# First rows of x loaded during the weight setup, rotary angles moved to GpSimd, weight splits reordered

**Profile.** The page is one execution under the profiler, slowest core; times in us unless marked ns, Lnnn a source line. Parts: engine busy times, 40 slices in busy tenths (PEclk is TensorE's granted clock), DMA queues, the critical chain, the costliest instruction groups (busy, mean ns, idle before and its releaser), DMA issues. The chain is left out here.

```text
span 2949.7 us, 86195 instructions
## 1 busy us (share of the span) xinstructions
PE 2696.9 (91%) x27500; PEld 1815.7 (62%) x27500; DVE 2101.2 (71%) x5517; ACT 2092.3 (71%) x5577; POOL 1230.3 (42%) x1737
## 2 busy tenths in 40 slices
PE   1778787799999999999999999999999999999997
PEld 1444444366666666666666666666666666666663
DVE  5666676567777777777777777777777777777764
ACT  4545555377777777777777777777777777777772
POOL 4010101244444445555554554444445555555422
PEclk7889898899999999999999999999999999999998
DMA  5545555533333334433333434333334433333324
GB/s 181 185 148 181 181 182 190 208 119 126 123 117 120 129 127 151 146 122 127 118 127 121 161 119 158 118 118 124 125 117 160 146 126 123 120 129 117 119 87 139
DMA packets 116658, 408.20 MB, mean 138 GB/s; under 512 B 16338, under 2 KB 41234, under 8 KB 83090
## 3 DMA queue, kind: packets, MB, share of 16 engines
q0 software_dynamic: 38720, 273.17, 27.2%
q1 hardware_dynamic: 77906, 134.63, 13.9%
HBM read 352.17 MB, written 47.19 MB: 135 GB/s over the span
## 5 line engine op out<-in xcount | busy, mean ns | idle before, releaser
L1172 DVE SCALAR_TENSOR_TENSOR PH<-SS,st,PH 128x544 f16<-128x544 f32 x512 | 475.6, 929 | 1.2 <-ACT PH L1106 1.2
L1159 DVE COPY SS<-SN 128x32 f32<-128x32 f32 x512 | 177.0, 346 | 391.9 <-PE bank L100 371.2
L1106 ACT ACTIVATE PH<-SS,st 128x544 f16<-128x544 f32 x512 | 382.5, 747 | 74.4 <-DVE st L1168 68.4
L98 PE MATMUL bank<-PT,KV 128*128 128x128 f16 x2048 | 370.2, 220 | 33.9 <-ACT PT L1113 33.9
L1064 ACT ACTIVATE SS<-SS,st 128x544 f32<-128x544 f32 x512 | 388.5, 759 | 0.1
L1160 DVE CUSTOM_DVE_ANT_0 SS<-bank,MK,mnew 128x512 f32<-128x512 f32 x512 | 380.8, 744 | 0.3 <-issue 0.3
L99 PE MATMUL bank<-PT,KV 128*128 128x128 f16 x2048 | 369.5, 219 | 0.0
L100 PE MATMUL bank<-PT,KV 128*128 128x128 f16 x2048 | 369.5, 219 | 0.0
L1319 PEld LDWEIGHTS bank<-ident,PH 128*128 128x128 f16 x4096 | 293.2, 98 | 123.4 <-DVE PH L1172 3.1
L1112 ACT ACTIVATE PT<-bank 128x512 f32<-128x512 f32 x512 | 302.9, 592 | 78.7 <-PE bank L1320 78.5
L1319 PE MATMUL bank<-ident,PH 128*128 128x128 f16 x4096 | 341.3, 219 | 2.1 <-DVE PH L1172 2.1
(11 more groups left out here) (279 smaller groups left out, 7600.3 us busy)
## 6 DMA issues: line engine op xcount, KB each, us to landing
bg_raw<-in_bulk SPq DMA_DIRECT2D x75, 512.0 KB, 4.2
w_split<-bg_split SPq DMA_DIRECT2D x80, 256.0 KB
W<-w_split SPq DMA_DIRECT2D x40, 512.0 KB, 6.0
kv_split<-bg_split SPq DMA_DIRECT2D x128, 128.0 KB
VN<-VH SPq DMA_DIRECT2D x256, 32.0 KB, 1.8
YT<-in_x SPq DMA_DIRECT2D x5, 1024.0 KB, 6.3
x_rows<-X SPq DMA_DIRECT2D x4, 1024.0 KB, 4.3
KV<-kv_split,ic POOLq DMA_INDIRECT x256, 5.9
```

The costliest lines, as they stand in the source:

```text
L98: pe.matmul(psum, left(0), right(0), start=first, stop=False, skip_group_check=True)
L1106: act.activation(PH[:, j % 2, 0, :], SS[:, j % 2, :], ACT.Copy, scale=st[:, j % 2, 4:5]).then_inc(s["ph_hi"], 1)
L1172: dve.scalar_tensor_tensor(PH[:, j % 2, 1, :], SS[:, j % 2, :], st[:, j % 2, 4:5], PH[:, j % 2, 0, :], ALU.mult, ALU.subtract).then_inc(s[ ...
```

**Timings so far.**

| what | value |
|---|---|
| time, median of 3 runs (lowest to highest) | 2958.99 us (2953.11 to 2961.53) |
| the profiled execution: its time, its span | 2951.49 us, 2949.7 us |
| busy share of the span: TensorE, VectorE, ScalarE, GpSimd | 91%, 71%, 71%, 42% |
| mean granted TensorE clock (1 is full speed) | 0.972 |
| 0 to 25 us: busy TensorE, VectorE, ScalarE, GpSimd | 0.00, 7.06, 4.77, 19.14 us; DMA 272 GB/s |
| 25 to 50 us | 5.66, 15.58, 20.71, 11.87 us; DMA 148 GB/s |
| 50 to 75 us | 3.74, 16.26, 8.97, 4.89 us; DMA 116 GB/s |
| 75 to 100 us | 16.52, 14.88, 9.50, 4.72 us; DMA 117 GB/s |

**Reference program.**

```python
x = x + L0_ffn(L0_cond(x, ids0, W0), A, B, Wr, br)          # W0[ids0] per sequence, then 8 gated rank-16 adapters
x = x + L1_ffn(L1_cond(x, ids1, W1, b1, A1, B1), up, down, perm)   # linear + adapter, permuted 16-head gelu ffn
x = x + L2_ffn(L2_cond(x, W2c, ids0), W, b, Wq, Wk, A, Bm)
x = x + L3_ffn(L3_cond(x, Wq, Wk, Wv, Wo, ..., block_table, cache_seqlens), lora_A, lora_B, W, bias, lora_weights)

# in L3_cond
inv_freq = 1.0 / THETA ** (arange(0, D, 2) / D)
pos = cache_seqlens[:, None] + arange(seqlen)[None, :]
freqs = pos[..., None] * inv_freq
cos, sin = jnp.cos(freqs), jnp.sin(freqs)
q, k = rope(q), rope(k)          # [t1*cos - t2*sin, t2*cos + t1*sin]
```

**Patch.**

- The loads are put in a new order: four small constants (`head`), the first three weights, the other small constants, the other weights, and then the first 512 rows of `x`, into the buffer `YT`, which now is allocated beside the weights. `early_layers` no longer loads them.
- Engines wait at first for `head` alone. GpSimd starts the gathers of `W1R` before it zeroes `BD0` and `BD2`.
- ScalarE and VectorE split five weights before `W1R`, then the others, and `BD0` and `BD2` come last.
- VectorE only computes the product of position and frequency, into `sin`. The reduction by 2 pi is done by GpSimd in `early_layers`, in eight passes over 128x1024 float32 during the first group, after the products that read the adapter rows `BG` (the scratch is in the same memory) and before ScalarE writes `QS` there.
- The absolute value (VectorE) and the two sine passes (ScalarE) stand at the start of `attention`.
- GpSimd's loop over groups starts at 1, the first group being written ahead of it.

```diff
--- before.py
+++ after.py
@@ -83,6 +83,7 @@
...
             "len": keep("seqlen", [P, NB], F32),
+            "halfpi": keep("halfpi", [P, 1], F32),
             "kvidx": keep("kvidx", [P, HP, NB], I32),
...
@@ -116,7 +117,7 @@
...
             "idx1": sb("idx1", [U * R, NT], I32), "ids": sb("ids", [1, NB], I32),
-            "hmask": sb("hmask", [U * R, P], F32),
+            "hmask": sb("hmask", [U * R, P], F32), "YT": sb("YT", [P, 2, KC, U * P], F16),
         }
...
@@ -161,20 +162,17 @@
...
         freq = sb("freq", [P, HD // 2], F32)
-        halfpi = sb("halfpi", [P, 1], F32)
-
-        ang, turns, rest, rest2 = (W1R[:, i, 0:NT * HD // 2].rearrange("p (t f) -> p t f", t=NT) for i in range(4))
-
-        small_in = sem("small_in")
+
+        small_in, first_in = sem("small_in"), sem("first_in")
         raw_in = [sem(f"raw_in{i}") for i in range(RS)]
...
         w1_hi, w1_lo, w1_t, w1_out = sem("w1_hi"), sem("w1_lo"), sem("w1_t"), sem("w1_out")
-        bt_out, angle, trig = sem("bt_out"), sem("angle"), sem("trig")
-
-        small = [(res["identf"], a["c_ident"]), (iota, a["c_iota"]), (pmod, a["c_pmod"]),
-                 (condi, a["cond_rep"]), (permi, a["perm_cols"]), (id1, a["adapter_rep"]),
+        bt_out, trig = sem("bt_out"), sem("trig")
+
+        head = [(permi, a["perm_cols"]), (condi, a["cond_rep"]), (pmod, a["c_pmod"]), (res["identf"], a["c_ident"])]
+        small = [(iota, a["c_iota"]), (id1, a["adapter_rep"]),
                  (pgi, a["page_rep"]), (leni, a["len_rep"]), (posi, a["pos_rep"]),
...
@@ -188,27 +186,37 @@
...
             def _(sp):
-                for dst, src in small:
-                    sp.dma_start(dst[...], src).then_inc(small_in, 16)
-                for n, (src, _, cols, _) in enumerate(plan):
+                def load(n):
+                    src, _, cols, _ = plan[n]
                     if n >= RS:
...
                     sp.dma_start(raw[:, n % RS, 0:cols], a[src]).then_inc(raw_in[n % RS], 16)
+
+                for dst, src in head:
+                    sp.dma_start(dst[...], src).then_inc(first_in, 16)
+                for n in range(RS):
+                    load(n)
+                for dst, src in small:
+                    sp.dma_start(dst[...], src).then_inc(small_in, 16)
+                for n in range(RS, len(plan)):
+                    load(n)
+                sp.dma_start(w["YT"][:, :, :, :].rearrange("p h c t -> p (h c t)").bitcast(F32).rearrange("p (u d) -> p u d", u=U),
+                             a["x"][0:U * P, :].rearrange("(u p) d -> p u d", p=P)).then_inc(bt_out, 16)
 
...
                                  BT1[:, c, :, :].rearrange("p h n -> p (h n)")).then_inc(bt_out, 16)
-                sp.wait_ge(bt_out, 16 * KC)
+                sp.wait_ge(bt_out, 16 * KC + 16)
 
...
             def _(pool):
-                pool.memset(w["BD0"][:, :, :, :], 0.0).then_inc(zeroed, 1)
-                pool.memset(w["BD2"][:, :, :, :], 0.0).then_inc(zeroed, 1)
-                pool.wait_ge(small_in, 16 * len(small))
+                pool.wait_ge(first_in, 16 * len(head))
                 for c in range(KC):
...
                                             bass.IndirectOffsetOnAxis(permi[:, c:c + 1], 0)).then_inc(gath1, 16)
+                pool.memset(w["BD0"][:, :, :, :], 0.0).then_inc(zeroed, 1)
+                pool.memset(w["BD2"][:, :, :, :], 0.0).then_inc(zeroed, 1)
                 pool.wait_ge(rows_ready, 1)
...
@@ -216,7 +224,7 @@
...
             def _(act):
-                act.wait_ge(small_in, 16 * len(small))
+                act.wait_ge(first_in, 16 * len(head))
                 act.activation(res["ident"][:, :], res["identf"][:, :], ACT.Copy).then_inc(trig, 1)
...
@@ -231,16 +239,16 @@
...
 
-                for n in range(3):
+                for n in range(5):
                     split(n)
...
                 act.activation(w["bias1"][:, :], W1R[:, :, 2 * D], ACT.Copy).then_inc(w1_hi, 1)
-                split(3)
+                split(5)
                 for n in range(2 * KC):
                     w1_evac(n)
-                for n in (4, 5):
+                for n in range(6, len(plan)):
                     split(n)
...
@@ -249,34 +257,15 @@
...
                         act.activation(w[name][q, 0, :, q], G[q, :, layer, :], ACT.Copy).then_inc(bd_hi, 1)
-                for n in range(6, len(plan)):
-                    split(n)
-
-                act.wait_ge(angle, 9)
-                act.activation(res["sin"][:, :, :], rest[:, :, :], ACT.Sin).then_inc(trig, 1)
-                act.activation(res["cos"][:, :, :], rest2[:, :, :], ACT.Sin, bias=halfpi[:, 0:1],
-                               scale=-1.0).then_inc(trig, 1)
 
...
             def _(dve):
-                dve.wait_ge(small_in, 16 * len(small))
+                dve.wait_ge(first_in, 16 * len(head))
                 dve.tensor_copy(condf[:, :], condi[:, :]).then_inc(ints, 1)
...
                 dve.tensor_copy(permf[:, :], permi[:, :]).then_inc(ints, 1)
-                dve.tensor_copy(id1f[:, :], id1[:, :]).then_inc(ints, 1)
-                dve.tensor_copy(pgf[:, :], pgi[:, :]).then_inc(ints, 1)
-                dve.tensor_copy(res["len"][:, :], leni[:, :]).then_inc(ints, 1)
-                dve.tensor_copy(posf[:, :], posi[:, :]).then_inc(ints, 1)
-                dve.wait_ge(ints, 6)
-                dve.tensor_scalar(w["idx1"][:, :], id1f[:, :], float(R), pmod[0:U * R, 1:2], ALU.mult, ALU.add).then_inc(ints, 1)
-                for hp in range(HP):
-                    dve.tensor_scalar(pgh[:, hp, :], pgf[:, :], float(RP), float(hp * PAGES * RP), ALU.mult, ALU.add).then_inc(ints, 1)
-                dve.wait_ge(ints, 7 + HP)
-                dve.tensor_scalar(res["kvidx"][:, :, :], pgh[:, :, :], pmod[:, 2:3], None, ALU.add).then_inc(ints, 1)
-                for c in range(KC):
-
-                    dve.tensor_scalar(w["OH"][:, c, :], iota[:, :], permf[:, c:c + 1], None, ALU.is_equal).then_inc(ints, 1)
+                dve.memset(res["halfpi"][:, :], float(np.pi / 2)).then_inc(ints, 1)
 
...
@@ -284,13 +273,33 @@
...
 
-                for n in range(3):
+                for n in range(2):
+                    split(n)
+                dve.wait_ge(small_in, 16 * len(small))
+                dve.tensor_copy(id1f[:, :], id1[:, :]).then_inc(ints, 1)
+                dve.tensor_copy(pgf[:, :], pgi[:, :]).then_inc(ints, 1)
+                dve.tensor_copy(res["len"][:, :], leni[:, :]).then_inc(ints, 1)
+                dve.tensor_copy(posf[:, :], posi[:, :]).then_inc(ints, 1)
+                dve.wait_ge(ints, 7)
+                dve.tensor_scalar(posf2[:, :], posf[:, :], pmod[:, 0:1], None, ALU.add).then_inc(ints, 1)
+                dve.tensor_scalar(w["idx1"][:, :], id1f[:, :], float(R), pmod[0:U * R, 1:2], ALU.mult, ALU.add).then_inc(ints, 1)
+                for hp in range(HP):
+                    dve.tensor_scalar(pgh[:, hp, :], pgf[:, :], float(RP), float(hp * PAGES * RP), ALU.mult, ALU.add).then_inc(ints, 1)
+                dve.wait_ge(ints, 9 + HP)
+                dve.tensor_scalar(res["kvidx"][:, :, :], pgh[:, :, :], pmod[:, 2:3], None, ALU.add).then_inc(ints, 1)
+                for c in range(KC):
+
+                    dve.tensor_scalar(w["OH"][:, c, :], iota[:, :], permf[:, c:c + 1], None, ALU.is_equal).then_inc(ints, 1)
+
+                dve.tensor_tensor(res["sin"][:, :, :], posf2[:, :].unsqueeze(2).to_broadcast([P, NT, HD // 2]),
+                                  freq[:, :].unsqueeze(1).to_broadcast([P, NT, HD // 2]), ALU.mult).then_inc(ints, 1)
+                for n in range(2, 5):
                     split(n)
...
                                              ALU.mult, ALU.subtract).then_inc(w1_lo, 1)
-                for n in range(3, 6):
+                for n in range(5, len(plan)):
                     split(n)
...
@@ -298,29 +307,6 @@
...
                                           ALU.subtract).then_inc(bd_lo, 1)
-
-                dve.wait_ge(w1_lo, KC)
-                dve.wait_ge(w1_hi, KC + 1)
-                c1, c2, c3 = cody_waite()
-                n = [0]
-
-                def step(ins):
-                    n[0] += 1
-                    ins.then_inc(angle, 1)
-                    dve.wait_ge(angle, n[0])
-                step(dve.memset(halfpi[:, :], float(np.pi / 2)))
-                step(dve.tensor_scalar(posf2[:, :], posf[:, :], pmod[:, 0:1], None, ALU.add))
-                step(dve.tensor_tensor(ang[:, :, :], posf2[:, :].unsqueeze(2).to_broadcast([P, NT, HD // 2]),
-                                       freq[:, :].unsqueeze(1).to_broadcast([P, NT, HD // 2]), ALU.mult))
-                step(dve.tensor_scalar(rest[:, :, :], ang[:, :, :], float(1.0 / TWO_PI), MAGIC, ALU.mult, ALU.add))
-                step(dve.tensor_scalar(turns[:, :, :], rest[:, :, :], MAGIC, None, ALU.subtract))
-                step(dve.scalar_tensor_tensor(rest[:, :, :], turns[:, :, :], -c1, ang[:, :, :], ALU.mult, ALU.add))
```

(44 more changed lines are left out.)

**Forecast.** The prediction took the serial 70 us head before the first split of x as the bound, with a TensorE-filled chain behind it: 18 us gained there, less 1.5 us for contention, forecasting 2942 us, range 2933 to 2951.

**Effect.** The kernel needs nearly the same time, 0.22% less.

The changed kernel takes 2951.93 us, the median of 9 runs (2948.95 to 2954.72), against 2958.99 us before (9 runs, 2953.11 to 2962.64): a ratio of 0.9978, 95% interval [0.9968, 0.9988]. About 7 us were gained where 17 were forecast.

What follows compares the result with a forecast made beforehand.

Steps and rivals of the forecast that it cites:

- The rotary passes, the sines and the wait for x: Setup before the first split of x: with three late weight splits, these were the 18.5 us after VectorE's block-diagonal weights.
- the sum: Head up to the first split of x: 18.5 - 3.5 (splits) - 1.5 (steps between parts) + 4.5 = 18 us gained.
- The 4.5 us: Start of setup: gathers wait for four loads, not fourteen, starting near 5 us; 4 to 5 us reach the end of setup.
- the absolute value and the sines at the start of attention: Start of attention: 3.5 us, ending before GpSimd reaches the tables at 566.64 us, so no cost.
- way to the other side: First group and setup: passes hold VectorE up 20 us, gathers of G behind zeroing eat the early start; 2963 us, slower 0.02.
- The second term: First group: eight GpSimd passes, 20 us beside the path where GpSimd idles 109 us; 1.5 us taken off for slowing VectorE.

Runs made afterwards that it cites:

- the run with one pause: The changed kernel with a single VectorE memset of 128 columns right behind the product of position and frequency; 2933.66 us, against 2953.15 before the change.

**Why the prediction was wrong: one gather held up, and GpSimd in the way of VectorE.**

The change moved loads and splits in the setup, and the rotary reduction to GpSimd. The forecast was 2942 us, 17 us faster; 2951.93 us was measured, 7 us faster (ratio 0.9978, interval [0.9968, 0.9988]).

**The main cause.** One gather of the per-sequence weights G, 0.95 us by itself, took 15.28 us on GpSimd, because VectorE ran nine instructions with two SBUF operands each from 20.09 to 34.66 us without a gap. All later gathers shifted behind it, ScalarE waited 12.41 us for G, and the first split of x started at 60.83 us. A memset of 0.17 us before each of eight of VectorE's splits, with nothing else changed, removed the long gather, brought the first split to 53.28 us and the kernel to a ratio of 0.9945, interval [0.9928, 0.9961], to the one before the change. On the 2958.99 us of before this is 2942.7 us, 16.3 us less, where the forecast lay. How closely it lies there is luck: in that run's trace attention starts 12.7 us earlier than before the change (547.27 against 559.99 us), and the interval spans 11.5 to 21.3 us.

**What was right.** The rotary passes, the sines and the wait for x did leave the head: the first split of x starts 8.93 us earlier and doesn't wait for x. The forecast put it 18 us earlier, at about 51.8 us. With the gathers of G replaced by plain loads it starts at 50.91 us, so the size of the sum held without those gathers, to within 1 us. One term of it, though, came out right by luck. The 4.5 us were to come from starting the gathers early; they came from the new order of the splits. Those of DN and QK, which before the change took VectorE from 41.16 to 45.57 us, after the transposes of W1R and ahead of the block-diagonal splits, are done by 34.99 us in that run, in time in which VectorE used to wait. That the absolute value and the sines at the start of attention cost nothing is in keeping with the trace: from the start of GpSimd's part of attention to its first use of the sine table it took 559.53 - 552.99 = 6.54 us, and 567.46 - 560.89 = 6.57 before.

**The step that failed.** The sum let 4.5 us of the early start of the gathers (4.22 us instead of 10.11) reach the end of setup, as if GpSimd kept its pace. By neither of the two ways did it get there. The gathers of W1R came early, but TensorE began to turn W1R at 32.60 us instead of 32.92. And the gathers of G, which set the end of setup after the change, ended later than before it: from the first gather to the last GpSimd took 28.7 us before (10.11 to 38.79) and 47.2 us after (4.22 to 51.43). The zeroing now in between is 7.0 us, the long gather 14.3 us beyond its 0.95. Of the 9.1 us that the first split of x missed the forecast by, the pauses gave back 7.55. The prediction did name the zeroing, on its way to the other side, but its sum has no term for it, nor for gathers held up beside VectorE. The sign was in the trace of before: there one gather of G took 2.73 us and three more 1.3 to 2.0, each under a VectorE split with two SBUF operands. Before, waits of 3.25, 7.88 and 5.99 us stood ahead of the splits of ATA, W1R and DN; after the change they start with their inputs ready, and the waits are gone.

**The second term.** For the eight GpSimd passes of the rotary reduction 20 us were forecast, and 1.5 us, given no working, for the harm by contention. They took 20.9 us, so their length was right, and cost 4.56 us, three times as much: with the passes cut to 16 columns the first group took 121.61 us instead of 126.17. Three of VectorE's background splits waited for an addition on GpSimd to end (2.35, 2.49 and 3.00 us instead of 1.23).

**The account.** 8.9 us gained up to the first split of x, 4.4 lost in the first group, 3.3 gained in the other three groups, makes 7.9 us at the start of attention; the medians differ by 7.1. The 3.3 us are the part that isn't explained: 2.75 of them lie in the fourth group, which took 120.1 us in the changed kernel and four of its variants and 122.4 in the other two, for no reason that was found.

The Trainium skill bears on the main cause in "SBUF — State Buffer", section "Who interferes with whom": a VectorE instruction with two SBUF inputs contends with a GpSimd instruction that reads SBUF, and whoever issues first keeps the shared port for its whole instruction while the other blocks. A gather reads its row numbers from SBUF, and the trace agrees in kind: in the run with one pause, gathers beside the one-input passes took 0.94 to 1.11 us and those issued inside a two-input split 1.90 to 1.97 us, waiting for its end. It agrees in the other direction too: each held background split ended 1.1 us after GpSimd's addition. It differs in length: one gather stayed out for nine instructions, not one.

**What to carry to other kernels.**

When a change makes one engine's work denser, look for the other engine that lived in its gaps: here VectorE's splits lost their waits, and GpSimd's gathers, which set the end of setup, stood still for 14 us. Price GpSimd work by what runs beside it: a gather under a one-input pass took 0.95 us, under a row of two-operand splits up to 15.28, and an addition on GpSimd held VectorE's split for up to 1.8 us. If such a gather is on the path, issue it before the row begins, or leave a gap for it: 0.17 us was enough.

**What the runs showed of the hardware that was not expected.**

- A GpSimd gather that met VectorE's gapless two-operand row, right behind one-input passes, stayed out to the row's end: 15.28, 14.58 and 14.14 us in three kernels with an unbroken row. Where one split in the row started 0.08 us late, it got in there, after 6.33 us.
- After one pause, gathers got in between splits that again ran without a gap (1.90 to 1.97 us each). Why the first one could not is not settled.
- The hold-up works in both directions: VectorE's split of 1.23 us took 3.00 us when a 2.35 us GpSimd addition had started 0.44 us before it.
